# Adding the scan's output bias with a one-row product on TensorE instead of an elementwise add on GpSimd

**Trace summary.** The page is one execution under the profiler, slowest core; times in us unless marked ns, Lnnn a source line. Parts: engine busy times, 40 slices in busy tenths (PEclk is TensorE's granted clock), DMA queues, the critical chain, the costliest instruction groups (busy, mean ns, idle before and its releaser), DMA issues.

```text
span 3267.9 us, 37596 instructions
## 1 busy us (share of the span) xinstructions
PE 2798.0 (86%) x12768; PEld 1639.8 (50%) x12768; DVE 2386.2 (73%) x4872; ACT 1373.4 (42%) x2554; POOL 629.8 (19%) x426
## 2 busy tenths in 40 slices
PE   4648899997989997898997989990369999999998
PEld 2545654454754444764445754440136656566564
DVE  6986788996688997687996685016867676776766
ACT  2734337744317754316772316544631231401313
POOL 2551002342001343000333000001000030400404
PEclk9988899998899998999998899995769999999999
DMA  5010000001000101000001000105020000000000
GB/s 162 1 36 11 1 1 17 24 14 51 1 1 10 26 19 51 1 1 7 23 20 54 1 1 11 27 17 126 0 35 1 1 14 1 1 14 1 14 1 14
DMA packets 57637, 65.99 MB, mean 20 GB/s; under 512 B 27756, under 2 KB 46689, under 8 KB 56801
## 3 DMA queue, kind: packets, MB, share of 16 engines
q1 hardware_dynamic: 57441, 63.51, 7.1%
HBM read 45.22 MB, written 9.88 MB: 17 GB/s over the span
## 4 chain that ended last, share of the span: by engine, by line
PE 56%; DVE 30%; ACT 5%; issue 5%; POOL 2%; DMA 1%; SPq 1%; DVEq 0%; ACTq 0%; POOLq 0%
PE psum L1838 14%; DVE arena L556 6%; PE psum L392 5%; PE psum L1064 4%; PE psum L916 3%; PE psum L1898 3%; PE psum L1178 3%; DVE arena L551 3%; PE psum L1082 3%; PE psum L896 2%; PE psum L332 2%; PE psum L272 2%; PE psum L907 2%; DVE arena L714 1%; DVE arena L564 1%
## 5 line engine op out<-in xcount | busy, mean ns | idle before, releaser
L1838 PE MATMUL psum<-weights,arena 128*128 128x384 f16 x3072 | 534.9, 329 | 4.2 <-DVE arena L2194 3.2
L392 PE MATMUL psum<-arena,weights 128*128 128x512 f32 (+1 forms) x1024 | 523.1, 593 | 5.2 <-ACT arena L466 5.2
L466 ACT ACTIVATE arena<-psum,minus_scale 128x512 f32<-128x512 f32 x512 | 350.7, 686 | 215.7 <-PE psum L392 213.8
L2197 DVE SCALAR_TENSOR_TENSOR arena<-psum,arena 128x384 f32<-128x384 f32 x480 | 295.7, 616 | 193.2 <-PE psum L1838 183.3
L1838 PEld LDWEIGHTS psum<-weights,arena 128*128 128x128 f16 x3072 | 304.2, 99 | 193.3 <-issue 8.5
L611 POOL TENSOR_TENSOR arena<-arena 128x1024 f32<-128x1024 f32 x96 | 206.2, 2148 | 506.0 <-DVE arena L556 505.5
L249 POOL TENSOR_SCALAR shifted<-mean_var 128x4 f32<-128x4 f32 x40 | 9.8, 245 | 1285.1 <-DVE mean_var L226 1285.1
L2073 POOL TENSOR_TENSOR arena<-arena 128x512 f32<-128x512 f32 x112 | 147.6, 1321 | 509.8 <-ACT arena L2012 499.5
L556 DVE TENSOR_TENSOR_SCAN arena<-weights,arena 128x1026 f32<-128x1026 f32 x96 | 220.4, 2296 | 13.3 <-ACT weights L459 2.4
L392 PEld LDWEIGHTS psum<-arena,weights 128*128 128x128 f32 (+1 forms) x1024 | 166.0, 163 | 99.0 <-ACT arena L466 12.8
L382 PE MATMUL psum<-arena 128*128 128x512 f16 x512 | 194.0, 379 | 4.0 <-DMA arena<-arena 4.0
(11 more groups left out here) (341 smaller groups left out, 5164.2 us busy)
## 6 DMA issues: line engine op xcount, KB each, us to landing
arena<-arena SPq DMA_DIRECT2D x64, 128.0 KB, 2.3
arena<-head_inv SPq DMA_DIRECT2D x32, 256.0 KB, 3.4
weights<-in_qkv SPq DMA_DIRECT2D x2, 3072.0 KB, 16.7
weights<-gate_upT_kept SPq DMA_DIRECT2D x4, 1408.0 KB, 6.5
x_all<-in_x SPq DMA_DIRECT2D x4, 1024.0 KB, 12.1
weights<-in_cWkv SPq DMA_DIRECT2D x4, 1024.0 KB, 11.3
out<-x_all SPq DMA_DIRECT2D x4, 1024.0 KB, 4.4
weights<-downT_kept SPq DMA_DIRECT2D x4, 640.0 KB, 7.1
```

What stands on the lines that cost most here:

```text
L392: pe.matmul(psum[0:rows, 3 + turn % 2, :], value_and_ones(kt, hd), expd[:, i % 2, :], start=kt == 0, stop=kt == NT - 1).then_inc(pv2_done, 1)
L466: a.activation(expd[:, i % 2, :], psum[:, i % 3, :], ACT.Exp, bias=minus_scale[:, :], scale=SCALE / QK ** 2).then_inc(exp_done, 1)
L1838: last = pe.matmul(psum[:, n % PROJ_BANKS, 0:W3], zT_parts[:, of_z, c, k * P:(k + 1) * P], w_parts[:, c, e, of_w, :], start=c == 0 and j == 0,
L2197: step_ = v.scalar_tensor_tensor(qkv[:, k, :], src, router_w[:, k, e:e + 1], qkv[:, k, :], ALU.mult, ALU.add)
```

**Starting point.**

- time, median of three runs: 3270.67 us
- the profiled execution's own time: 3269.65 us
- its span: 3267.9 us
- PE busy: 2798.0 us, 86%
- DVE busy: 2386.2 us, 73%
- POOL busy: 629.8 us, 19%
- chain that ended last, by engine: PE 56%, DVE 30%, POOL 2%
- line 790 on POOL (the bias add), four times: 4.52 us each, from 217.82, 711.15, 1219.89 and 1728.48 us
- DVE's wait for line 790 before its first add (line 803): 4.70 us in the first closing; none in the others
- line 423 on PE (the scan's output product): 128 instructions, 32 in each closing

**Reference program.**

```python
def _mamba_forward(x, W_in, b_in, ..., W_out, b_out, ln_g, ln_b):
    ...                                     # the scan gives y
    y = y * jax.nn.silu(x_gate)
    out = y @ W_out + b_out
    res = out + x                           # x: the layer-normed tokens
    mu = jnp.mean(res, axis=-1, keepdims=True)
    var = jnp.var(res, axis=-1, keepdims=True)
    return (res - mu) * jax.lax.rsqrt(var + LN_EPS) * ln_g + ln_b

x = x + _mamba_forward(_layernorm(x), ...)
x = x + cross attention, x + feed-forward, x + cosine attention, ...
```

**Change tried.** The product into each PSUM slice gets a third term, one row of ones times the bias row, and POOL no longer adds the bias. DVE now waits for the rebuilt input itself.

```diff
 def scan_out_pe(pe, heads):
     ...
     for k in range(NT):
         o = psum[:, 4 + k // 2, (k % 2) * D:(k % 2 + 1) * D]
         for c in range(DC):
-            last = pe.matmul(o, yT[:, c, k * P:(k + 1) * P], w_out[:, c, :], start=c == 0, stop=c == DC - 1)
+            pe.matmul(o, yT[:, c, k * P:(k + 1) * P], w_out[:, c, :], start=c == 0, stop=False)
+        last = pe.matmul(o, ones[0:1, :], b_out_all[0:1, :], start=False, stop=True)
         if k % 2:
             last.then_inc(mamba_psum, 1)

 def close_pool(g, b, heads):
     g.wait_ge(x_kept, NT)
-    g.tensor_tensor(res[:, :, :], res[:, :, :], b_out_all[:, :].unsqueeze(1).to_broadcast([P, NT, D]),
-                    ALU.add).then_inc(res_begun, 1)
     if heads:
         g.wait_ge(o_normed, CH)
     xb = x_all[:, bass.ds(b * NT, NT), :]
     g.tensor_tensor(xb, xb, ln_b.unsqueeze(1).to_broadcast([P, NT, D]), ALU.add).then_inc(ln_b_added, 1)
-    g.wait_ge(res_begun, 1)
     g.wait_ge(ln_b_added, 1)

 def close_add_dve(v, own, n):
-    v.wait_ge(res_begun, 1)
+    v.wait_ge(x_kept, NT)
     for g in range(NT // 2):
         v.wait_ge(mamba_psum, g + 1)
         ...
```

**Outcome.** Change in run time: +0.97%.

The kernel after the change takes 3303.5 us (median of four runs, 3302.28 to 3305.88) against 3271.44 us before (3269.95 to 3275.22, the same kernel run beside it): ratio 1.0097, 95% interval 1.008 to 1.0115. It is 32 us slower; the forecast was 3275.9 us, range 3270 to 3280.

A forecast was written before the change was run, and what follows sets the result against it. The prediction took DVE's chain to set the end of the closings, with DVE now waiting at PE's pace. First closing +0.5 us and three turns +4.8 us sum to +5.3 us, giving 3275.9 us, range 3270 to 3280.

The forecast's parts named there:

- the price of the one-row product: All four closings, on PE: 16 added instructions at the neighbours' spacing of 0.216 us each, 3.45 us a closing.
- the rest of the sum for a closing in the loop: Loop closings: fourth bank ready at 723.2, its add about 723.3 instead of 721.72, line 1295 1.6 us later; three turns +4.8.
- the work behind that add: Loop, behind the cosine attention's add: no loss of its own entered; the three turns' sum is +4.8 us.
- The first closing: Closing before the loop: last bank ready at 227.7, its add moves from 227.31 to about 227.8, +0.5 us.
- the clock's course: First closing: PE's earlier 9.11 us kept, 3.45 us added, with no term for a changed clock.
- What the removed add frees: DVE time in the closings: about 4.1 us in the first and 2.1 us in each turn, 10.4 us in all.
- TensorE would spend it: Closings: the freed DVE time is all spent waiting for PE; rival, short products hide, 3260.3 us; over 0.2% faster, chance 0.08.
- DVE would go from its own pace to TensorE's: Bank adds in the closings: a bank comes every 2.59 us, more than DVE needs for one.
- Head scaling: Last head scaling on DVE in the loop: 3.47 us beside POOL's add, 1.22 shortest; about 2.2 us a turn comes free.
- The side: Whole kernel: slower by 5.3 us; chances 0.08 faster by over 0.2%, 0.69 within 0.2%, 0.23 slower by over 0.2%.

**Why the prediction was wrong.**

**The main cause.** The one-row product was put between full ones, 16 changes of height in a closing, and each change costs TensorE 0.19 to 0.20 us at 2.4 GHz and 0.30 us at 1.2 GHz (six instructions take 1.68 us instead of 1.29, and 3.15 instead of 2.56). In the closing that runs alone the clock also stays at 1.2 GHz throughout, in all three traces with this mixture (one row in every closing, one row in the first only, 64 rows) and in none of the others. A bias product of 128 rows with the same columns in the same place takes 3280.8 us instead of 3303.5: 22.7 of the 32 us go with the height alone. With 64 rows the time is 3302.1 us, as with one.

**The step that failed** is the price of the one-row product: "I charge each instruction the spacing of its neighbours", 0.216 us, 3.45 us a closing. It rested on the length of another one-row product in the trace, about that of a full one. The length is indeed the same (374 ns at the least for one row, 377 for 128), but here it did not give the distance to the next start. After the change a closing in the loop takes TensorE 13.37 us instead of the 10.35 charged, and the cosine attention's first add, which comes behind the last bank's add on DVE, starts 4.6 us later than before and not 1.6. With the 128-row product, where the assumption holds, the closing takes 10.36 us and that add starts 1.7 us later: the rest of the sum for a closing in the loop was right. The forecast put the work behind that add at nothing, and there about 1.0 us more a turn was lost (0.8 to 0.9 us with the 128-row product, 0.7 to 0.9 with no bias at all).

The trace of before held the warning. The other one-row product starts at 270.92 us, behind 128-row ones and ahead of transposes, at full clock:

```profile
269.96 1.03 PE L871 MATMUL psum<-weights 128*77 128x256 f32 x4
270.92 0.65 PE L872 MATMUL psum<-bv_row,ones 1*77 1x256 f32 x2
271.50 1.10 PE L272 MATMUL psum<-ident,z_both 128*128 128x128 f32 x8
```

Its two instructions hold PE from 270.92 to 271.50, 0.58 us and not 0.43, and the four ahead of them from 269.96 on, 0.96 and not 0.86: 0.25 us for two changes.

The page "TensorEngine Tiling (Array Packing)" of the Trainium skill, section Key Properties, says that changing the tiling mode drains TensorE, and its section Available Configurations counts 128 rows as untiled and 64 and 32 as tiled by rows. The runs agree: six instructions take 1.68 us with 64 rows and with one row, 1.29 with 128. The scan's 96-row products, which stand between 128-row ones in this kernel, show no stop (in the kernel before, 669.89 to 670.10 us, 0.21 us for 512 bfloat16 columns, and 0.22 for its neighbours of 128 rows). The page "TensorE: Matmul & The Clock Gate" of the Trainium skill says, in its section Why this matters for your kernels, that a single product of 32 rows takes the time of one of 128; the lengths here agree, for one row (374 ns against 377). What the alternation costs shows in the spacing alone.

**The first closing** was to lose 0.5 us and lost 13.2. This is the second step that failed. TensorE spent 25.2 us there (8 x 3.15) against 9.1 before. Put beside the 128-row kernel's 13.7 us, 16 changes at 0.30 us explain 4.7 of the 11.5 us between them; the rest is products at 1.2 GHz that ran at 2.4 GHz there. The forecast took the clock's course from the trace of before as if the added work could not alter it. In the one trace with half the changes at the same columns (one-row products of 512 columns, one a bank) the clock rises, and this closing then costs 4.4 us over before; that speaks for a part of the changes in holding it down, but one trace does not show it. The short products have a part: when all 16 one-row instructions stand ahead of the full ones, without a gap, the granted clock falls from 1.00 to 0.57 behind them in each of the three closings of the loop.

**What was right.** What the removed add frees is real and small: with the bias left out altogether the kernel takes 3264.9 us, 7.6 us under before. The forecast said that TensorE would spend it, and that DVE would go from its own pace to TensorE's; DVE's idle time ahead of its bank adds went from 4.7 to 37.8 us. Head scaling without GpSimd beside it takes 1.22 us, as said. The side was right (slower), the size was off by a factor of six: +5.3 us forecast, +32 measured. Even at the price assumed, the change loses: with 128 rows, where that price holds, the kernel is 8.4 us slower than before.

**What stays open.** Outside the four closings 5.1 of the 32.6 us arise, as a sum of both signs. Between the end of the first closing and the start of the second the changed kernel makes up 2.8 us; kernels with a 128-row product or with no bias do nearly the same. Behind each closing of the loop it loses 1.0 us, where they lose 0.7 to 0.9, and ahead of the third and the fourth closing 0.9 to 1.0 us. The last batch and the tail, which have no closing, take 3.0 us more. The granted clock differs there in single stretches, but no run isolates it. Which of the changes and the short products keeps the clock of the first closing low, and in what shares, also stays open.

**What to carry to other kernels.**

A bias as a row of ones times a row is cheap only where it does not sit between products of 128 rows: make it as tall as its neighbours (ones times the bias over 128), or group the short ones and watch the clock behind them. Price a matmul by the distance from start to start in the mixture in which it will run, never by its own length. And before work is moved to an engine with slack, divide it by stages: here the last product of a closing in the loop had ended 1.8 us before its bank's add started (719.90 against 721.72 us), and TensorE was given 3.45 us ahead of it before any stop, so nothing could be won in the loop.

**What the runs showed of the hardware.**

- A change between a 128-row product and one of 64 rows or of one row costs TensorE 0.19 to 0.20 us at 2.4 GHz (1.68 us for six instructions instead of 1.29) and 0.30 us at 1.2 GHz (3.15 instead of 2.56). It scales with the number of changes: 16, 8 and 0 of them give a closing of 13.37, 11.80 and 10.36 us. A product of 96 rows between 128-row ones costs nothing of the kind (0.21 us from start to start).
- The granted clock fell, or stayed low, with no gap on TensorE where its products were short in rows: after 16 one-row instructions in 3.65 us at 2.4 GHz the granted clock was 0.57 in the next 4 us, with TensorE busy all the time. In the first closing it stayed at 0.50 for 25 us with TensorE busy in 24.86 of them with one row between the full products, and in 24.80 with 64 rows.
- An elementwise op of DVE over two SBUF operands took 3.47 us beside a GpSimd add over SBUF and 1.22 us without.
